# Plain fp32 products in two 64-column tiles for the late stages of a gather-and-tower kernel, with the remaining fields summed on VectorE and the first gather ahead of the second weight chunk

## The edit

From O1 on (piece 32) pieces are no longer split. TensorE multiplies the raw fp32 weights with a 64-column fp32 operand; K tiles with an even number write to the accumulator's partitions 0 to 63, those with an odd number to partitions 64 to 127, and the two are added when the result is turned, as before. One such product replaces two fp32r products. A slot of these late pieces comes free when the product is done. The operands of O1, A2, O2 and T1 are written once, with no low part. The sum over the fields in no pair becomes nine VectorE operations at piece 34, and the 64 folding matmuls go. The row numbers of the first gather are worked out first and by themselves; that gather is issued before the other numbers are ready, and only the second chunk waits for it (before, the third waited for two gathers and the fourth for four). The biases are added before the fourth piece, not before the first. ScalarE and VectorE take the first gathered rows before the bias. There are 52 and 3 warming matmuls, not 70 and 10. The dense inputs are loaded once, not twice, and used without a split.

```diff
+SPLIT_PIECES = START[3]
-GATHERS_BEFORE = {2: 2, 3: 4}
+GATHERS_BEFORE = {1: 1}
-REST_AT = [START[O1] + 4 + 2 * i for i in range(KT)]
-REST_KEEP_AT = 57
+REST_AT = START[O1] + 2
-WARMING, WARMING_LATE = 70, 10
+WARMING, WARMING_LATE = 52, 3
...
         @block.sync
-                if c >= RAW_SLOTS:
+                if c >= RAW_SLOTS and 2 * (c - RAW_SLOTS) < SPLIT_PIECES:
                     sp.wait_ge(w_lo, 2 * (c - RAW_SLOTS) + 2)
+                elif c >= RAW_SLOTS:
+                    sp.wait_ge(piece_done, 2 * (c - RAW_SLOTS) + 2)
...
         @block.gpsimd
+            pool.wait_ge(not_row_ready, 1)
+            pool.indirect_dma_start(not_rows[:, :], None, table, bass.IndirectOffsetOnAxis(ap=not_at[:, :], axis=0))\
+                .then_inc(rows_in[0], 16)
+            nc.gpsimd.memset(issue_mark[:, :], 0.0).then_inc(gathers_issued, 1)
             pool.wait_ge(row_ready, 1)
-            for g in range(GROUPS):
+            for g in range(1, GROUPS):
...
         @block.scalar
             for n in range(PIECES):
-                if n == 2:
+                if n == 3:
                     act.wait_ge(bias_in, 32)
                     nc.scalar.activation(bias[:, :], bias_raw, ACT.Copy).then_inc(bias_hi, 1)
-                if n == 3:
+                if n == 2:
                     for half in range(2):
                         act.wait_ge(not_turned, half + 1)
...
-                split(n)
+                if n < SPLIT_PIECES:
+                    split(n)
...
         @block.vector
+            def add_rest():
+                dve.wait_ge(t_ready, 2)
+                dve.wait_ge(spare_kept, 2)
+                dve.wait_ge(pair_kept, 6)
+                link(V.tensor_scalar(not_rest[:, :, :], xt[:, 0], share[:, 0:1], None, ALU.mult))
+                for slot in range(1, SLOTS):
+                    ins = V.scalar_tensor_tensor(out=not_rest[:, :, :], in0=xt[:, slot], scalar=share[:, slot:slot + 1],
+                                                 in1=not_rest[:, :, :], op0=ALU.mult, op1=ALU.add)
...
-                if n == 1:
+                if n == 3:
                     dve.wait_ge(consts_in, 16)
...
-                if n == 3:
+                if n == 2:
                     for half in range(2):
                         dve.wait_ge(not_hi, half + 1)
...
         @block.tensor
+            def whole_products(n):
+                s, half, side, k0 = piece_place(n)
+                wait_operand(s, half, side, k0)
+                pe.wait_ge(*arrived(n))
+                tiles = 2 if s != T1 else 4
+                columns = 2 * HALF // tiles
+                for kk in range(tiles):
+                    k = k0 + kk
+                    x = {O1: or_x[:, side, k, :], A2: and_sum[:, k // 4, k % 4, :], O2: or_h[:, k, :],
+                         T1: z[:, k // 4, k % 4, :]}[s]
+                    rows = slice(B * (k % 2), B * (k % 2) + B)
+                    w = raw_piece(n).rearrange("p k n -> p (k n)")[:, columns * kk:columns * (kk + 1)]
+                    ins = nc.tensor.matmul(accumulator(s, half)[rows], x, w, start=False, stop=False, skip_group_check=True)
+                ins.then_inc(piece_done, 1)
...
             pe.wait_ge(consts_in, 16)
-            pe.wait_ge(bias_picked, 1)
-            pe.wait_ge(bias_lo, 1)
-            add_bias(N1)
-            add_bias(N2)
             pe.wait_ge(rows_in[0], 16)
...
             for n in range(PIECES):
+                if n == END[N1, 0]:
+                    pe.wait_ge(bias_picked, 1)
+                    pe.wait_ge(bias_lo, 1)
+                    add_bias(N1)
+                    add_bias(N2)
...
-                products(n)
+                if n < SPLIT_PIECES:
+                    products(n)
+                else:
+                    whole_products(n)
-                if n in REST_AT:
-                    turn_rest(REST_AT.index(n))
```

More of the change, by code:

```diff
@@ L30 @@
 RAW_SLOTS, W_SLOTS = 6, 6
+SPLIT_PIECES = START[3]
 LOADED_APART = tuple(range(CHUNKS - 3, CHUNKS))
-GATHERS_BEFORE = {2: 2, 3: 4}
+GATHERS_BEFORE = {1: 1}
 PAIR_TURN_AT, PAIR_KEEP_AT = (5, 9, 11), (10, 14, 17)
 SETUP_REST_AT = 19
-REST_AT = [START[O1] + 4 + 2 * i for i in range(KT)]
-REST_KEEP_AT = 57
-AUX_AT, AUX_SPLIT_AT = 36, 48
-Z_SPLIT_AT = (START[T1] + 1, START[T1] + 3)
+REST_AT = START[O1] + 2
+AUX_AT = 36
 EVACUATE = {(N1, 0): 5, (N1, 1): 3, (N2, 0): 6, (N2, 1): 5, (A1, 0): 6, (A1, 1): 6, (O1, 0): 4, (O1, 1): 4,
@@ L104, in tower @@
         and_x = sb("and_x", [P, 2, 2, KT, P], FP32R)
-        or_x = sb("or_x", [P, 2, KT, P], FP32R)
-        and_h, or_h, z_x = not_x[:, 0], not_x[:, 1], not_h[:, 0]
+        or_x = sb("or_x", [P, 2, KT, B])
+        or_h = sb("or_h", [P, KT, B])
         not_rows = sb("not_rows", [P, H])
@@ L118, in tower @@
         bias_pick = sb("bias_pick", [P, len(SELECTED), 2, B], FP32R)
-        aux_raw = xt[:, 3:5, :, :].rearrange("p s k b -> p (s k b)")[:, 0:D1 + P]
-        aux_x = sb("aux_x", [P, D1 + P], FP32R)
+        aux_x = sb("aux_x", [DENSE + 1, D1 + P])
         w2 = sb("w2", [P, D1 // P, D2])
@@ L127, in tower @@
         z = sb("z", [P, 2, 4, B])
-        rest_fold = sb("rest_fold", [P, GROUPS, B])
         h1 = sb("h1", [P, D1 // P, B])
@@ L131, in tower @@
         y = sb("y", [1, B])
-        issue_mark = sb("issue_mark", [P, GROUPS])
-        small = sb("small", [P, 400])
+        issue_mark = sb("issue_mark", [P, 1])
+        small = sb("small", [P, 480])
+        not_at = sb("not_at", [P, 1], INT32)
         row_at = sb("row_at", [P, GROUPS], INT32)
@@ L148, in tower @@
         in_pair, slot_f, rest, other_rest = keep(PAIR_SLOTS * F), keep(PAIR_SLOTS * F), keep(F), keep(F)
-        count, inv, twice, once, t_share, share_f = keep(1), keep(1), keep(1), keep(1), keep(2), keep(2 * F)
-        rest_f, rest_share = keep(GROUPS * F), keep(GROUPS)
+        count, inv, twice, apart, mine, mine_rows, not_f = keep(1), keep(1), keep(1), keep(1), keep(1), keep(F), keep(1)
+        place_f, fields_f, not_0, slot_back = keep(1), keep(F), keep(1), keep(F)
+        share_f, share = keep(SLOTS * F), keep(SLOTS)
         ints_in, consts_in, out_done = sem("ints_in"), sem("consts_in"), sem("out_done")
@@ L160, in tower @@
         bias_zeroed, gathers_issued = sem("bias_zeroed"), sem("gathers_issued")
-        row_ready, slot_ready, rest_ready, spare_kept = (
-            sem("row_ready"), sem("slot_ready"), sem("rest_ready"), sem("spare_kept"))
-        rest_added, rest_kept = sem("rest_added"), sem("rest_kept")
+        not_row_ready, row_ready, slot_ready, spare_kept = (
+            sem("not_row_ready"), sem("row_ready"), sem("slot_ready"), sem("spare_kept"))
+        rest_kept = sem("rest_kept")
         bias_hi, bias_lo, bias_picked = sem("bias_hi"), sem("bias_lo"), sem("bias_picked")
-        aux_hi, aux_lo = sem("aux_hi"), sem("aux_lo")
         w_hi, w_lo, piece_done = sem("w_hi"), sem("w_lo"), sem("piece_done")
@@ L172, in tower @@
         hidden_hi, hidden_lo = sem("hidden_hi"), sem("hidden_lo")
[L173 to L177, removed]
+        t_ready, and_hi, and_lo, or_ready = sem("t_ready"), sem("and_hi"), sem("and_lo"), sem("or_ready")
+        and_first, and_summed = sem("and_first"), sem("and_summed")
+        or_h_ready, z_ready = sem("or_h_ready"), sem("z_ready")
         h1_ready, top2_done, h2_ready_act, h2_ready_dve, y_done, y_ready = (
@@ L206, in arrived @@
             return raw_in[c % RAW_SLOTS], 16 * (c // RAW_SLOTS + 1)
-        def split_steps(n):
-            return (slice(0, 2),) if n < PIECES - 1 else (slice(0, 1), slice(1, 2))
         block = ctx.enter_context(nc.Block())
@@ L261, in split @@
                     act.wait_ge(piece_done, n - W_SLOTS + 1)
-                for k in split_steps(n):
-                    nc.scalar.activation(w_part[:, n % W_SLOTS, 0, k], raw_piece(n)[:, k], ACT.Copy).then_inc(w_hi, 1)
+                nc.scalar.activation(w_part[:, n % W_SLOTS, 0], raw_piece(n), ACT.Copy).then_inc(w_hi, 1)
             def evacuate(s, half):
@@ L287, in or_operand @@
             def or_operand(side):
-                nc.scalar.activation(or_x[:, side, :, 0:B],
+                nc.scalar.activation(or_x[:, side, :, :],
                                      xt[:, bass.ds(slot_reg[4 + side], 1), :, :]
-                                     .rearrange("p o k b -> p (o k) b"), ACT.Copy).then_inc(or_hi, 1)
+                                     .rearrange("p o k b -> p (o k) b"), ACT.Copy).then_inc(or_ready, 1)
             slot_reg = []
             for n in range(PIECES):
-                if n == 2:
+                if n == 3:
                     act.wait_ge(bias_in, 32)
                     nc.scalar.activation(bias[:, :], bias_raw, ACT.Copy).then_inc(bias_hi, 1)
-                if n == 3:
+                if n == 2:
                     for half in range(2):
@@ L342, in _ @@
                             .then_inc(and_first, 1)
[L343 to L346, removed]
                     if n == END[O1, half] + EVACUATE[O1, half]:
```

(125 more changed lines are left out.)

10 lines of the change are left out of this document (4 added, 6 removed).

## The program it belongs to

```python
e = jnp.stack([tbl_0[ids[:, 0]], ..., tbl_7[ids[:, 7]]], axis=1)            # 512 x 8 x 1024
x_not = jnp.take(field_vectors, not_idx, axis=1)
t = jnp.tanh(jax.nn.relu(x_not @ Wn1 + bn1) @ Wn2 + bn2)                     # stages N1, N2
iv = field_vectors.at[:, not_idx, :].set(t)
def pair_fuse(pairs, W1, b1, W2, b2):
    v = jnp.concatenate([jnp.take(iv, pairs[:, 0], axis=1), jnp.take(iv, pairs[:, 1], axis=1)], axis=-1)
    return jax.nn.relu(v @ W1 + b1) @ W2 + b2
and_out = pair_fuse(and_pairs, Wa1, ba1, Wa2, ba2)                           # stages A1, A2 (two pairs)
or_out = pair_fuse(or_pairs, Wo1, bo1, Wo2, bo2)                             # stages O1, O2 (one pair)
sum_res = and_out.sum(axis=1) + or_out.sum(axis=1) + jnp.einsum('bfh,f->bh', iv, remaining)
z = sum_res / count
h = jnp.concatenate([z, dense_ctx], axis=1)
h = jnp.maximum(h @ W_top1 + b_top1, 0.0)                                    # stage T1
h = jnp.maximum(h @ W_top2 + b_top2, 0.0)
y = h @ W_top3
```

## The kernel as it stood

| | |
|---|---|
| median of 3 runs (lowest to highest) | 140.35 us (137.04 to 140.68) |
| profiled execution, slowest core (1) | span 138.6 us |
| spans of all cores in it | 131.8 us (core 4) to 138.6 us (core 1) |
| mean granted clock | core 1: 0.825; core 4: 0.974 of 2.4 GHz |
| busy on core 1: TensorE, VectorE, ScalarE | 128.1, 99.5, 90.2 us |
| moved on core 1 | 38.65 MB; 340 GB/s from 20 to 50 us, 16 GB/s from 120 to 125 us |
| first gather | issued at 5.7 us, 10.7 us to landing |

### Its profile

One profiled execution on the slowest core, in us unless ns is written; L12 is line 12 of the kernel. 1 busy time (PEld: TensorE's weight loads), 2 busy tenths in 40 slices (PEclk: granted clock), 3 DMA queues, 4 the chain that ended last, 5 costly groups with the idle time before them and its releaser, 6 DMA issues.

```text
span 138.6 us, 1756 instructions; the slowest of 8 cores (131.8 to 138.6 us)
## 1 busy us (share of the span) xinstructions
PE 128.1 (92%) x624; PEld 111.3 (80%) x624; DVE 99.5 (72%) x138; ACT 90.2 (65%) x119; POOL 6.2 (4%) x14
## 2 busy tenths in 40 slices
PE   6992089999999899999999999999999999998994
PEld 6992079888888688888888888898888888887992
DVE  3713276945389899999998759729973999976901
ACT  0350509935699995999776789078907969477430
POOL 3380000000000000001000000000000000000000
PEclk9999658988888888888888888888888888888887
DMA  5799999999999999999999999999999999500000
GB/s 48 227 313 289 306 331 359 328 336 324 352 355 314 341 348 312 331 341 343 312 336 326 338 354 339 342 331 353 342 341 326 314 287 393 215 4 0 0 5 0
DMA packets 6410, 38.65 MB, mean 279 GB/s; under 512 B 850, under 2 KB 978, under 8 KB 2434
## 3 DMA queue, kind: packets, MB, share of 16 engines
q1 hardware_dynamic: 5474, 35.67, 76.9%
q0 software_dynamic: 576, 2.10, 5.1%
q10 hardware_dynamic: 352, 0.77, 1.8%
HBM read 38.54 MB, written 0.00 MB: 278 GB/s over the span
## 4 chain that ended last, share of the span: by engine, by line
PE 79%; DMA 9%; ACT 6%; issue 1%; DVE 1%; ACTq 1%
PE PS L663 59%; DMA xt<-biases 8%; PE PS L601 6%; PE PS L558 4%; PE PS L589 4%; ACT w_part L263 3%; PE PS L574 3%; PE PS L722 2%; ACT xt L313 1%; DMA int_in<-ints 1%; PE PS L669 1%; DVE bias L495 1%; ACTq L255 1%; ACT out_rows L271 1%; ACT bias L296 1%
## 5 line engine op out<-in xcount | busy, mean ns | idle before, releaser
L435 DVE TENSOR_TENSOR w_part<-w_raw,w_part 128x1024 fp32r<-128x1024 f32 (+1 forms) x69 | 80.3, 1204 | 20.5 <-ACT w_part L263 20.4
L263 ACT ACTIVATE w_part<-w_raw 128x1024 fp32r<-128x1024 f32 (+1 forms) x69 | 68.9, 1040 | 7.9 <-DMA w_raw<-weights 4.3
L663 PE MATMUL PS<-w_part,not_x 128*128 128x512 f32 x112 | 29.9, 426 | 0.0
L663 PEld LDWEIGHTS PS<-w_part,not_x 128*128 128x128 f32 x112 | 23.2, 211 | 4.4
L663 PE MATMUL PS<-w_part,and_x 128*128 128x512 f32 x96 | 25.9, 435 | 0.0
L663 PEld LDWEIGHTS PS<-w_part,and_x 128*128 128x128 f32 x96 | 20.8, 218 | 4.1
L663 PE MATMUL PS<-w_part,or_x 128*128 128x512 f32 x64 | 18.9, 443 | 0.0
L663 PE MATMUL PS<-w_part,not_h 128*128 128x512 f32 (+1 forms) x80 | 18.5, 389 | 0.0
L271 ACT ACTIVATE out_rows<-PS 128x512 f32<-128x512 f32 (+1 forms) x12 | 6.8, 565 | 16.3 <-PE PS L663 16.3
L663 PEld LDWEIGHTS PS<-w_part,not_h 128*128 128x128 f32 x80 | 14.6, 219 | 1.8
L663 PEld LDWEIGHTS PS<-w_part,or_x 128*128 128x128 f32 x64 | 13.4, 219 | 2.2
(11 more groups left out here) (90 smaller groups left out, 69.7 us busy)
## 6 DMA issues: line engine op xcount, KB each, us to landing
w_raw<-weights SPq DMA_DIRECT2D x31, 1024.0 KB, 11.9
w_raw<-weights SPq DMA_DIRECT2D x6, 512.0 KB, 8.7
w<-w_top ACTq DMA_DIRECT2D x1, 512.0 KB, 24.7
cst<-consts ACTq DMA_DIRECT2D x1, 103.0 KB
xt<-aux ACTq DMA_DIRECT2D x2, 42.5 KB
xt<-biases ACTq DMA_DIRECT2D x2, 28.0 KB
pair_rows<-table,row_at POOLq DMA_INDIRECT x3, 17.7
int_in<-ints SPq DMA_DIRECT2D x1, 18.0 KB, 1.8
```

The source lines that it names most:

```text
L263: nc.scalar.activation(w_part[:, n % W_SLOTS, 0, k], raw_piece(n)[:, k], ACT.Copy).then_inc(w_hi, 1)
L435: V.tensor_tensor(w_part[:, n % W_SLOTS, 1, k], raw_piece(n)[:, k], w_part[:, n % W_SLOTS, 0, k].bitcast(FP32), ALU.subtract).then_inc(w_l ...
L663: ins = nc.tensor.matmul(accumulator(s, half), x_part, w, start=False, stop=False, skip_group_check=True)
```

## Forecast, written ahead of the run

The weight stream was taken to bound the kernel: last chunk at 118.5 us, 1.5 to 2 us for two last pieces, tail 5.9 us, a span of 126 us; timed runs 1.5 us above, so 127.5 us, range 123.5 to 133.5.

## Timing with the edit

Faster: a run takes 3.4% less time than it did.

The changed kernel takes 133.24 us (median of 4 runs, 131.91 to 134.13), the kernel before beside it 139.12 us (137.04 to 140.68). The ratio is 0.966 (95% interval 0.955 to 0.977): faster, by a good third of what was forecast.

What follows compares the result with a forecast made beforehand.

Steps and rivals of the forecast that it cites:

- the direction: Whole kernel: faster than the kernel before, chance 0.83; within 2% 0.04, slower 0.13.
- the limit: Whole kernel: the weight stream sets the end, as TensorE would finish near 123 us, ahead of what the stream allows.
- the size: Whole kernel: a time of 127.5 us, range 123.5 to 133.5.
- where the stream ends: End of the weight loads: bytes hardly change, so the last chunk lands at 118.5 us.
- The two later terms: After the last chunk: two last pieces without a split 1.5 to 2 us, then a tail of 5.9 us.
- The slowest core: From span to time: timed runs lie about 1.5 us above the profile's span of 126 us, giving 127.5 us.
- TensorE's chain: TensorE from first product to last: shortened by 7.5 and 8 us, ending near 123 us instead of 138.6.
- the start: First pieces: bias moved back and gather issued earlier, first products near 13 us, some 7.5 us off TensorE's chain.
- the folds: Remaining fields: 64 folds leave TensorE, about 8 us; nine VectorE operations off the path replace them.
- The price of a plain product: Late pieces: a 512-column plain product takes 1.18 us; with both tiles side by side a piece costs 1.18 us, as before.
- That way to the slower side: Late products: the two tiles run one after the other, 36 pieces pay 42 us more, near 165 us; slower 0.13.

## Looking back

### Why the forecast had the direction and the limit right, and the size wrong

**The main cause of what was measured.** The kernel got 4 to 5 us faster mainly because the way from the last weight chunk to the end became shorter. The last chunk lands near 122 us in both kernels (medians 122.1 and 122.7 us). Behind it the kernel before had ScalarE and VectorE split the last pieces and T1's operand in turn before TensorE could multiply; the changed kernel multiplies as soon as a piece lands. On core 4 of the kernel before VectorE ended its last split at 125.4 us, 3.4 us after the last landing (timeline; L435 splits weights, L483 T1's operand):

```profile
122.67 1.22 DVE L435 TENSOR_TENSOR w_part<-w_raw,w_part 128x1024 fp32r<-128x1024 f32 x1
123.80 0.42 DVE L483 TENSOR_TENSOR not_h<-z,not_h 128x256 fp32r<-128x256 f32 x1
124.14 1.29 DVE L435 TENSOR_TENSOR w_part<-w_raw,w_part 128x512 fp32r<-128x512 f32 x2
```

With that split put back for the last 12 pieces only, the changed kernel took 136.7 us, not 133.5, with the chunk landing within 0.3 us of the same time: 3.2 of the 4.7 us by which it leads the kernel before on that chip.

**The step that failed: where the stream ends.** The forecast put the last chunk at 118.5 us, 1.5 to 2 us for the last two pieces and 5.9 us behind them: 126 us. On core 4 the last load landed at 122.1 us, the last product ended 1.2 us later, at 123.3 us, and 5.4 us followed: 128.7 us. The two later terms were a little too long and by luck made up for 1 us; the first was 3.6 us too early. The forecast had taken a landing at 118.2 us out of the chain of waits of the kernel before. That chain shows only the chunk that something waited for; three more loads of 512 KB came behind it, at 119.5, 120.8 and 122.0 us. A last landing is read from the last issue and its time to landing (107.6 + 14.4 us), not from the last DMA in the chain. Nor is it read from the point where the stream's rate drops: most bytes had arrived by 119 us, but the last loads landed up to 3 us later, with few of the core's 16 DMA engines still busy. Windows of core 4 of the kernel before (last two columns: share of the 16 engines that was busy, GB/s; 0.06 is one engine):

```profile
115.00:118.00 3.00, 3.00 (x18) 2.38 (x17) 3.00 (x4) 2.08 (x3) 0.00 (x0) 1.00 0.85 328
118.00:119.00 1.00, 1.00 (x6) 0.79 (x5) 1.00 (x2) 0.73 (x1) 0.00 (x0) 1.00 0.34 139
119.00:120.00 1.00, 1.00 (x6) 0.83 (x5) 0.81 (x2) 1.00 (x3) 0.00 (x0) 1.00 0.13 53
120.00:121.00 1.00, 0.51 (x4) 0.26 (x2) 1.00 (x3) 1.00 (x3) 0.00 (x0) 1.00 0.06 25
121.00:122.00 1.00, 0.88 (x8) 0.88 (x8) 1.00 (x1) 1.00 (x2) 0.00 (x0) 1.00 0.04 16
```

**The slowest core.** The forecast took one core's 126 us and added 1.5 us. The time is the slowest core's, and the last landing varies from 121.0 to 124.6 us between cores. In the profiled execution the median core took 129.8 us. On the slowest core the last load landed at 124.6 us, 6.1 us later than forecast; 7.7 us followed, as much as the forecast had allowed, which makes 132.3 us, and the timed value was 134.1 us, 1.8 us above the span.

**The base of the comparison.** The forecast's 12.9 us less were counted from 140.35 us, while in the profiled execution beside it cores at a granted clock of 0.825 set the time. Without such executions the change is 3.4%, about 4.7 us of some 137.5.

**TensorE's chain: 15.5 us counted, not decisive, as the forecast itself said.** The forecast took 7.5 us off for the start and 8 us for the folds, and then let the stream decide. That was right. The fourth piece began 3.6 us earlier (median 21.4 us, before 25.0), but O1 began at 72.6 to 74.7 us against 71.7 to 75.2 us on the four cores with a full clock before: the early start is lost waiting for chunks. With the folds given back to TensorE, the time rose by 1.9 us, not 8, and only on four cores at a lower granted clock (0.91 to 0.93 on average); the four at 0.96 stayed within 0.3 us. With 2 MB of the weights of A2 not loaded the changed kernel's time was 0.929 of the kernel before's, not 0.966, some 5 us less: the stream is its limit there. The kernel before fell by 3 to 5 us with the same 2 MB less; it was bound by the stream too, save on cores at a granted clock near 0.82, whose chain the forecast had read.

The stream ran at a mean of 335 to 340 GB/s from 30 to 110 us on every core, in both kernels. The Trainium skill, "DMA: Bandwidth & Descriptors", section Where 436 GB/s comes from, puts the limit of HBM for one core at about 358 GB/s; the trace comes close to it, and no run here shows which part of the way sets it.

**The price of a plain product: right.** The forecast had a late piece cost TensorE what four split products had cost, if the two tiles run side by side. They do: pairs start 7 ns apart and a piece takes 0.89 us at full clock, where four split products took 0.94 us (12 of them 2.81 us in the kernel with the split put back). With all products in one tile it takes 1.73 us, more than the 1.5 us in which 512 KB arrive, and the kernel takes 151.4 us. That way to the slower side was real, though priced too high: a piece cost 0.84 us more, not 1.18 us (in part as the clock was full and the forecast's rows are of a core at 0.81), so 36 pieces make 30 us and not 42; 18 us of it show, the rest went where TensorE had waited for chunks. The Trainium skill, "TensorEngine Tiling (Array Packing)", section Theoretical Speedup, gives up to twofold for a dimension of 64 or less; the trace agrees, with 1.73 us over 0.89 us, 1.9 times.

**What stays open.** The remaining 1.5 us of the gain are not told apart between the folds, O1 and A2 without a split, and the start; the folds put back cost nothing on cores at a granted clock of 0.96. Which of the 16 DMA engines finishes last, and why, stays open too. How much a start as late as before would cost was not shown, since the run that put its order back moved the first product by less than 1 us.

### What to carry to other kernels

When a stream that all work needs runs without a gap, look up the landing of its last load on every core, and forecast the end as that plus what must follow: here work saved ahead of it was worth little, and work behind it counted in full. The split by other engines cost little while they kept up with the stream, and 3.2 us once the stream had ended; take such work out of the last pieces first. Products with 64 rows and plain fp32 weights cost TensorE no more here than a high and low split, but only with neighbours in different halves of the columns.

### What the runs showed of the hardware

Two streams of plain fp32 products in the two halves of the columns cost about half of one: 0.89 against 1.73 us for two K tiles of 512 columns. And bytes left out do not always shorten a stream: 2 MB less where all slots were full brought the last landing forward by 2.6 us, 2 MB less where slots were free by 4 to 5 us, of the 6 us that they take at 335 GB/s. And a stream that has all but ended still holds back its last loads: on core 4 of the kernel before the rate fell from 328 to 16 GB/s between 118 and 122 us, and the last four loads of 512 KB landed 1.2 to 1.3 us apart in that time.
